# Cross-attention: the rotation of the keys done by GpSimd in a loop of its own instead of by VectorE

**Profile.** One profiled execution on the slowest core, in us unless ns is written; L12 is line 12 of the kernel. 1 busy time (PEld: TensorE's weight loads), 2 busy tenths in 40 slices (PEclk: granted clock), 3 DMA queues, 4 the chain that ended last, 5 costly groups with the idle time before them and its releaser, 6 DMA issues. The chain is left out here.

```text
span 1599.9 us, 21025 instructions
## 1 busy us (share of the span) xinstructions
PE 1357.6 (85%) x6454; PEld 805.2 (50%) x6472; DVE 1217.6 (76%) x1909; ACT 641.5 (40%) x1210; POOL 124.8 (8%) x88
## 2 busy tenths in 40 slices
PE   6999948778878778776999994789884799999989
PEld 6665445565646655653444442456552344444434
DVE  4999869999999999993588888178886466854951
ACT  2333346666666566661122222355543243232000
POOL 1001000000000000000000000100000000332730
PEclk9999978999999899988999997899997799999999
DMA  6999753644536536447355365201113466553110
GB/s 252 381 386 411 281 184 97 212 164 158 199 119 219 209 99 230 158 158 261 138 204 190 143 203 205 79 34 60 39 59 132 166 234 227 180 181 122 78 66 40
DMA packets 122685, 278.30 MB, mean 174 GB/s; under 512 B 11088, under 2 KB 39664, under 8 KB 119952
## 3 DMA queue, kind: packets, MB, share of 16 engines
q1 hardware_dynamic: 98448, 203.26, 36.3%
q10 hardware_dynamic: 24192, 74.46, 12.1%
HBM read 212.43 MB, written 58.75 MB: 169 GB/s over the span
## 5 line engine op out<-in xcount | busy, mean ns | idle before, releaser
L2202 PE MATMUL psum<-big 128*128 128x512 bf16 x1024 | 223.6, 382 | 4.0 <-DVEq L66 4.0
L1160 PE MATMUL psum<-at_t,kr 128*128 128x512 f32 x256 | 134.4, 673 | 42.0 <-ACT at_t L1043 42.0
L2202 PEld LDWEIGHTS psum<-big 128*128 128x128 bf16 x1024 | 100.7, 98 | 126.7 <-issue 7.6
L1141 PE MATMUL psum<-kr_t,qs 128*128 128x257 f32 x512 | 117.6, 382 | 7.0 <-ACT qs L1003 4.9
L1448 PE MATMUL psum<-big,shared 128*128 128x512 f32 x256 | 112.2, 599 | 10.9 <-DVEq L66 10.9
L715 PE MATMUL psum<-big 128*128 128x512 f32 x256 | 112.5, 595 | 0.0
L1141 PEld LDWEIGHTS psum<-kr_t,qs 128*128 128x128 f32 x512 | 95.5, 190 | 30.2 <-issue 12.6
L170 POOL TENSOR_TENSOR sd<-ve,power 128x1 f32<-128x1 f32 x40 | 28.4, 709 | 1027.3 <-DVE ve L1399 735.3
L2113 DVE TENSOR_TENSOR prod<-prod,psum 128x1024 f32<-128x1024 f32 x32 | 39.1, 1221 | 88.3 <-PE psum L2202 88.3
L1160 PEld LDWEIGHTS psum<-at_t,kr 128*128 128x128 f32 x256 | 51.8, 213 | 105.4 <-issue 93.5
L1843 PE MATMUL psum<-big,xq_t 128*128 128x512 bf16 x367 | 91.6, 401 | 10.9 <-ACTq L66 6.1
(11 more groups left out here) (197 smaller groups left out, 2578.1 us busy)
## 6 DMA issues: line engine op xcount, KB each, us to landing
big<-gate_up_q SPq DMA_DIRECT2D x64, 512.0 KB, 3.7
w<-in_gate_up SPq DMA_DIRECT2D x18, 1024.0 KB, 5.6
rows<-in_bit_w ACTq DMA_DIRECT2D x32, 512.0 KB, 9.1
big<-in_gate_up SPq DMA_DIRECT2D x16, 1024.0 KB, 8.9
gate_up_q<-q SPq DMA_DIRECT2D x32, 512.0 KB, 3.4
raw<-in_bit_w ACTq DMA_DIRECT2D x32, 512.0 KB, 6.9
w<-in_down SPq DMA_DIRECT2D x12, 1024.0 KB, 11.5
kv<-in_ctx SPq DMA_DIRECT2D x36, 256.0 KB, 3.3
```

The lines of the kernel that those rows point to most:

```text
L1141: ins = pe.matmul(banks[t][:, 0:L], qs[:, u, cc, t * P:(t + 1) * P], kr_t[:, u % 2, cc, :], start=cc == 0, stop=cc == CH - 1)
L1160: ins = pe.matmul(banks[6 + cc][:, :], kr[:, u, j, cc * P:(cc + 1) * P], at_t[:, j, :], start=j == 0, stop=j == NC - 1)
L2202: ins = pe.matmul(banks[4 * v + 2 * part + s % 2], gu[:, s, part, k * P:(k + 1) * P], x3[:, 4 * h:4 * h + 4, k, :], start=k == 0, stop=k = ...
```

**Starting point.**

| what | value |
|---|---|
| time, median of 3 runs | 1604.96 us (1602.68 to 1610.3) |
| profiled execution, its own time | 1601.71 us |
| its span | 1599.9 us |
| TensorE busy in the span | 1357.6 us (85%) |
| VectorE busy | 1217.6 us (76%) |
| ScalarE busy | 641.5 us (40%) |
| GpSimd busy | 124.8 us (8%) |

**Task.**

```python
# x (32, 32, 1024); ctx_512 (32, 257, 256): 32 batches, 257 keys of 256 values each; 16 heads
sin, cos = _rope_tables(l, D_C, kv_c.dtype)
kv_rope = kv_c * cos[None] + _rotate_half(kv_c) * sin[None]      # the rotation of the keys
q_r = jnp.einsum('bshq,hqr->bhsr', q_big, W_qr)
k_r = jnp.einsum('bld,hdr->bhlr', kv_rope, W_kr)
scores = jnp.einsum('bhsr,bhlr->bhsl', q_r, k_r)
attn = jax.nn.softmax(scores, axis=-1)
ctx_c = jnp.einsum('bhsl,bld->bhsd', attn, kv_rope)
ctx_lat = jnp.einsum('bhsd,hkd->bshk', ctx_c, w_kc_kv)
out = ctx_lat.reshape(b, s, H * K) @ Wo.T
```

**Change tried.** The function `rope` moves, operation for operation, from VectorE's block to GpSimd's. GpSimd gets a loop over the 8 turns with four rotations in each, and an order semaphore of its own; its two first rotations stand ahead of the loop as they did on VectorE. The waits for the loaded keys, for the rotation before and for a free `kr` buffer, and the signal `roped`, are the same. VectorE keeps maxima, reciprocals and quantization.

```diff
         dve_order = es.enter_context(nc.semaphore("p2_dve_order"))
+        pool_order = es.enter_context(nc.semaphore("p2_pool_order"))
...
                 pool.memset(kr_t[:, :, :, L - 1:L], 0.0).then_inc(roped.sem, 1)
+                order = Order(pool_order)
+
+                def rope(b, u, loads, first=False):
+
+                    v, hd = u % 2, DC // 2
+                    pool.wait_ge(kv_in[v].sem, kv_in[v].at(loads))
+
+                    pool.wait_ge(roped.sem, roped.at(b))
+                    pool.tensor_tensor(out=half[:, :, 0:hd], in0=kv[:, v, :, hd:DC],
+                                      in1=sin[:, :, 0:hd], op=ALU.mult).then_inc(order.sem, order.one())
+                    pool.tensor_tensor(out=half[:, :, hd:DC], in0=kv[:, v, :, 0:hd],
+                                      in1=sin[:, :, hd:DC], op=ALU.mult).then_inc(order.sem, order.one())
+
+                    if not first:
+                        pool.wait_ge(mixed.sem, mixed.at(CH * (b - U + 1)))
+                    pool.tensor_tensor(out=kr[:, u, :, :], in0=kv[:, v, :, :],
+                                      in1=cos[:, :, :], op=ALU.mult).then_inc(order.sem, order.one())
+                    pool.wait_ge(order.sem, order.so_far())
+                    pool.tensor_tensor(out=kr[:, u, :, :], in0=kr[:, u, :, :],
+                                      in1=half[:, :, :], op=ALU.add).then_inc(order.sem, order.one())
+                    pool.wait_ge(order.sem, order.so_far())
+                    pool.tensor_tensor(out=kr[:, u, :, :], in0=kr[:, u, :, :],
+                                      in1=over_first(end[:, v, :], NC), op=ALU.subtract)\
+                        .then_inc(roped.sem, 1)
+
+                pool.wait_ge(fixed_in.sem, fixed_in.at(5))
+                rope(0, 0, 1, True)
+                rope(1, 1, 1, True)
+                start, turned_by = order.so_far(), U * 4
+                with pool.Fori(0, TURNS) as turn:
+                    order.start(start + turn * turned_by)
+                    for u in range(U):
+                        rope(U * turn + u + 2, (u + 2) % U, U // 2 * turn + u // 2 + 2)
+                    order.counted(turned_by)
...
                 dve.wait_ge(fixed_in.sem, fixed_in.at(5))
-                rope(0, 0, 1, True)
-                rope(1, 1, 1, True)
                 reduce(0, 1)
-                base, per = order.so_far(), U * (4 + 3 + 4 + 1 + 2 + 1)
+                base, per = order.so_far(), U * (3 + 4 + 1 + 2 + 1)
...
-                        rope(b + 2, (u + 2) % U, U // 2 * turn + u // 2 + 2)
                         dve.wait_ge(exp_done.sem, exp_done.at(HQ * (b + 1)))
                         dve.reciprocal(rsum[:, v, :], esum[:, v, :]).then_inc(rsum_ready.sem, 1)
```

More of the change, by code:

```diff
@@ L901, in _ @@
                 w_free.open(dve)
[L903 to L924, removed]
                 def reduce(v, n):
```

**Forecast.** The prediction took VectorE to bound the stage: 2.4 us lost less 1.3 us freed is +1.1 us a batch, x32 = +35 us, about 1640 us, with 1585 to 1685 us as the range.

**Effect.** Slower: a run takes 2.4% more time than it did.

| kernel | time, median | ratio to the kernel before, 95% interval |
|---|---|---|
| before | 1607.92 us (1602.68 to 1610.3, 5 runs) | |
| changed | 1643.48 us (1640.71 to 1645.71, 5 runs) | 1.0235 [1.0216, 1.0255] |

What follows compares the result with a forecast made beforehand.

Steps and rivals of the forecast that it cites:

- What bounds the stage: Stage over 32 batches: VectorE sets its 498 us, 15.6 us a batch; TensorE is busy for less than 80%.
- What is freed: VectorE's queue before the reciprocal: of the rotation's 2.7 us a batch, about 1.3 us freed, as the exponentials end 1.45 us in.
- What is lost to the shared port: VectorE beside GpSimd's rotation in the stage: up to 4.0 us a batch lost, counted as 2.4 us.
- The price of one: One GpSimd operation on 512 elements costs VectorE 1.0 us, by proportion from 0.52 us for 256 elements.
- The share: Of up to 4.0 us, 2.4 us a batch lost; maxima and waits, a quarter or more of a batch, lose nothing.
- The rotation on GpSimd: GpSimd's five operations a batch: 4.4 us, easily hidden in 15.6 us.
- The way to the other side: GpSimd's operations fall mostly into maxima and waits, or run unhindered: 42 us freed, 1563 us; chance of faster 0.2.

**Why the prediction was right.**

The main cause of the measured outcome: VectorE sets the time of this stage, and GpSimd's rotation stops VectorE's two-input operations while it reads SBUF. That costs 67 us: where the kernel before took 1604.2 us the changed one takes 1.0235 times that, 1641.9 us, and with GpSimd's operations left out and all its waits and signals kept it took 1575.2 us. Taking the rotation out of VectorE's queue gives back only 29 us (1604.2 less 1575.2 us). (By the intervals of the ratios, 1.0216 to 1.0255 and 0.9803 to 0.9845, the two terms are good to some 5 us each way.) Their difference, 38 us, is the loss by the ratio and no second measurement of it; the medians of the two kernels, taken together on another occasion, lie 35.6 us apart.

**What bounds the stage.** The prediction took VectorE, busy for 94% of it. It held: in the changed kernel VectorE's operations (465.7 us) and the wait before the reciprocal (44 us) fill 97% of the stage's 524.9 us, and a kernel in which GpSimd did work that nobody waited for, beside an unchanged VectorE, took 100 us more (1704.4 against 1604.2 us). This is what a bound is: whatever stands in its way goes into the total. TensorE's granted clock fell too, from 0.91 to 0.87 in the mean over the stage, but it goes with the longer stage and does not make it: with only the reciprocal put ahead of the rotation it was 0.87 as well, and VectorE's operations had their lengths of before (1225 ns for `q<-q,top`), and with GpSimd's operations left out it was 0.94, and the wait for the exponentials was no shorter.

**What is freed.** The prediction took 1.3 us of the rotation's 2.7 us a batch as freed, as the reciprocal behind it must wait for ScalarE's exponentials anyway. The mechanism held. The rotation had filled that wait for nothing. Bared, the wait is 1.4 us in the changed kernel, and with the reciprocal put ahead of the rotation and nothing else changed, the kernel took 1653.7 us, 49.5 us more. The size was somewhat off: measured 29 us, 0.9 us a batch. The step left out that a faster VectorE waits longer: with GpSimd's operations left out it waited 1.6 us a batch for the exponentials, where the prediction had 1.45 us, and 15.3 us in the stage for the block maxima that come back by DMA, where it had waited 10.2 us.

**What is lost to the shared port.** The prediction read this from one place ahead of the stage, where a GpSimd operation on 256 elements had made VectorE's next one 0.52 us longer. It put one on 512 elements at 1.0 us, a rotation at up to 4.0 us, and what VectorE would lose of that at 2.4 us a batch, since its maxima and its waits cannot lose anything. The price of one held: where a `q<-q,top` began beside a running operation of GpSimd it took 2.18 us instead of 1.22 us, 0.96 us more. The share was a guess: a quarter or more of a batch that cannot lose anything leaves 3.0 us or less, and nothing leads from there to 2.4 us. Measured it is 67 us, 2.1 us a batch. Against the kernel without GpSimd's operations VectorE is busy for 84 us more in the stage (465.7 against 381.7 us), 2.7 us a batch; 20 us of these took the place of waits, for the block maxima (0.5 us where it was 15.3 us) and for the exponentials (45.6 us where it was 51.4 us). That it is this, and not the handing over or the lateness of the keys, is shown by one comparison: with GpSimd's operations replaced by fills as long as an undisturbed rotation (5.4 us a batch, the same waits and signals), which read nothing, the kernel took 1578.1 us, and VectorE's two-input operations kept their lengths (1225 and 291 ns, where the rotation had made 1700 and 578 ns of them). In the changed kernel itself TensorE stood idle for only 0.7 us in all before it turned rotated keys, and that for ScalarE. The two terms, what is freed and what is lost, came out 0.4 and 0.3 us smaller than predicted, and their difference, 1.1 us a batch forecast and 1.1 us measured, is closer than either. That closeness is luck: the two misses cancelled.

The Trainium skill, page "SBUF — State Buffer", section "Who interferes with whom", says that a VectorE instruction with two SBUF inputs contends with a GpSimd instruction that reads SBUF and not with one that only writes, and that `tensor_reduce` never contends. The runs agree in all three: 1700 ns beside the rotation, 1225 ns beside fills, and 681 ns against 684 ns for the maxima.

**What was off without harm.** The rotation on GpSimd was put at 4.4 us, by proportion from an operation on 256 elements. Undisturbed it takes 5.3 us (1.27 us for 512 elements, 0.72 us for 256), and in the changed kernel the five recorded means add up to 7.8 us, since GpSimd waits for VectorE as VectorE waits for it. It is still hidden in a batch of 16.9 us. The loss was put at 2.4 of 4.4 us, more than half of GpSimd's time, and was 2.1 of 5.3 us, so here too two misses worked against each other.

**The way to the other side.** The prediction's 1563 us, if the two engines had not hindered each other, was the right size for that case: 1575 us is what it takes without GpSimd's operations. How much less would be lost if GpSimd's operations were steered into the maxima and the wait for the exponentials was not tried. The trace accounts for the loss in the stage, 36.9 us from the first reciprocal to the last (488.0 and 524.9 us). VectorE is busy for 5.3 us more (460.3 and 465.7 us): the longer operations slightly outweigh the rotation that left. It is idle for 31.6 us more: 43 us more for the exponentials, 10 us less for the block maxima, and 2 us less in small gaps. By mean lengths its operations are 2.75 us a batch longer; recorded lengths overlap their neighbours by up to 0.1 us, which leaves a sum of lengths looser than one of busy times.

**What to carry to other kernels.**

Before work is moved from a busy VectorE to an idle GpSimd, look in the trace for a place where both run: if operations with two SBUF inputs are longer there, reckon with up to GpSimd's undisturbed time added to VectorE's, less what falls on VectorE's idle time, or on its reductions of PSUM. Here 5.3 us a batch on GpSimd made VectorE's operations 2.7 us longer and cost 2.1 us, to remove 2.7 us from VectorE; beside a VectorE that did the rotation too, they cost 3.1 us. And look at what the moved work was hiding: work that stands between a producer and a wait costs only its excess over that wait, and only the excess is freed.

**What the runs showed of the hardware.**

- GpSimd's fills of 512 elements (528 ns each) left VectorE's two-input operations alone but lengthened its small `TENSOR_SCALAR` operations on 256 16-bit elements, from 219 to 340 ns in the mean for one of them. The Trainium skill, page "SBUF — State Buffer", section "Who interferes with whom", says that `tensor_scalar` can enter a 2-port mode, and that VectorE in such a mode contends with GpSimd; these lengths agree with that.
- The holding up is mutual: a GpSimd operation of 1.27 us was recorded as 3.20 us, as it was issued 2.07 us before the end of a VectorE operation, and the next VectorE operation stood for 0.96 us.
- VectorE's maxima of PSUM and its reciprocal, with one input in SBUF, were not held up by a running operation of GpSimd. In the changed kernel 15 of 31 pairs of maxima began beside one, and a pair took 1.28 us, as in the other 16; 23 of 32 reciprocals did, and all took 177 to 180 ns.
- GpSimd's f32 multiply and add of 128x512 take 1.27 us undisturbed and of 128x256 0.72 us; VectorE's take 0.69 and 0.42 us.
